# A decoder layer on one core: the order of calls written anew, the drain written out, four shared groups placed in it

**Profiler page.** The page is one execution under the profiler, slowest core; times in us unless marked ns, Lnnn a source line. Parts: engine busy times, 40 slices in busy tenths (PEclk is TensorE's granted clock), DMA queues, the critical chain, the costliest instruction groups (busy, mean ns, idle before and its releaser), DMA issues.

```text
span 767.5 us, 17191 instructions
## 1 busy us (share of the span) xinstructions
PE 643.1 (84%) x5461; PEld 491.3 (64%) x5504; DVE 445.0 (58%) x1166; ACT 466.9 (61%) x1102; POOL 462.6 (60%) x780
## 2 busy tenths in 40 slices
PE   1447789999999999999999999999860989999782
PEld 0213456767767767677677677767750878898762
DVE  1234556687777777877777768756643333333226
ACT  3024557869678677696786876866642346666620
POOL 5115547577777786777777767667534226666730
PEclk9956889999999999999999999999995899999987
DMA  8332343443524534345245353333103213332183
GB/s 244 79 68 55 85 129 83 125 110 101 145 60 134 142 84 138 103 106 150 57 133 142 84 139 95 88 101 102 51 29 89 57 44 83 91 86 80 39 217 112
DMA packets 70854, 77.94 MB, mean 102 GB/s; under 512 B 9298, under 2 KB 58343, under 8 KB 70640
## 3 DMA queue, kind: packets, MB, share of 16 engines
q1 hardware_dynamic: 66416, 68.39, 34.2%
q0 software_dynamic: 4352, 8.47, 3.2%
HBM read 54.30 MB, written 22.64 MB: 100 GB/s over the span
## 4 chain that ended last, share of the span: by engine, by line
PE 59%; DVE 14%; issue 9%; ACT 8%; POOL 5%; DMA 3%; SPq 1%; another core or an unknown queue 0%; POOLq 0%; ACTq 0%; DVEq 0%
PE banks L954 7%; PE banks L292 7%; PE banks L696 6%; PE banks L916 5%; PE banks L314 4%; PE banks L936 4%; PE banks L243 3%; DVE mx L1277 3%; PE banks L706 3%; PE banks L736 3%; PE banks L303 2%; POOL qk_r L1523 2%; PE banks L254 2%; ACT prob L1172 2%; DVE biased L1391 2%
## 5 line engine op out<-in xcount | busy, mean ns | idle before, releaser
L1172 ACT ACTIVATE prob<-banks 128x512 f32<-128x512 f32 x192 | 115.7, 603 | 54.9 <-PE banks L699 54.0
L696 PE MATMUL banks<-kst,qst 48*128 48x128 bf16 (+1 forms) x512 | 79.0, 257 | 41.2 <-DVE mx L1277 13.8
L1277 DVE TENSOR_REDUCE mx<-banks 128x2 f32<-128x512 f32 x128 | 88.0, 687 | 43.6 <-PE banks L706 41.8
L954 PE MATMUL banks<-info,xprobT 128*128 128x128 f32 (+1 forms) x832 | 105.7, 278 | 0.6 <-issue 0.6
L1585 POOL TENSOR_SCALAR_AFFINE_SELECT prob<-prob 128x256 f32<-128x256 f32 (+1 forms) x192 | 93.1, 492 | 21.6 <-ACT prob L1172 21.3
L954 PEld LDWEIGHTS banks<-info,xprobT 128*128 128x128 f32 (+1 forms) x832 | 99.1, 194 | 3.9 <-ACT xprobT L1060 2.8
L1610 POOL DMA_INDIRECT sorted_rows<-row,place x64 | 64.9, 1014 | 45.4 <-DVE place L1428 30.8
L1273 DVE TENSOR_REDUCE mx<-banks 128x4 f32<-128x512 f32 x64 | 44.1, 690 | 72.1 <-remote 40.9
L696 PEld LDWEIGHTS banks<-kst,qst 48*128 48x128 bf16 x512 | 29.9, 96 | 85.0 <-DVE mx L1277 26.1
L1060 ACT COPY xprobT<-banks 128x512 f32<-128x512 f32 (+2 forms) x128 | 64.7, 506 | 22.7 <-PE banks L936 22.7
L1306 DVE TENSOR_REDUCE xmax<-banks 128x1 f32<-128x896 f32 x64 | 62.6, 978 | 27.0 <-PE banks L916 17.3
(11 more groups left out here) (185 smaller groups left out, 1602.8 us busy)
## 6 DMA issues: line engine op xcount, KB each, us to landing
infoT<-in_ctxT SPq DMA_DIRECT2D x16, 800.5 KB, 6.3
info<-in_ctx SPq DMA_DIRECT2D x16, 448.0 KB, 4.4
kst<-k_stack SPq DMA_DIRECT2D x32, 192.0 KB
info<-in_ctx SPq DMA_DIRECT2D x16, 320.0 KB
q_parts<-parts SPq DMA_DIRECT2D x32, 96.0 KB, 2.6
k_stack<-parts SPq DMA_DIRECT2D x32, 96.0 KB, 2.8
qst<-q_parts SPq DMA_DIRECT2D x32, 96.0 KB
infoT<-sorted_rows SPq DMA_DIRECT2D x36, 65.0 KB, 1.8
```

Of the source, the lines that this page charges most:

```text
L696: pe.matmul(alpha_bank[:, c * w:(c + 1) * w], lhsT=q[:, h, qs], rhs=k[:, h, keys], start=(c == 0), stop=False, skip_group_check=True)
L954: mm = pe.matmul(ps[:, V_BANK, u * P:(u + 1) * P], lhsT=xprobT[hf][0:w, m - blocks[0], :], rhs=info[0:w, m, :], start=(m == blocks[0]), st ...
L1172: act.activation(prob[n % 2][:, kind * 512:(kind + 1) * 512], ps[:, G_BANK, :], ACT.Exp, scale=SCALE).then_inc(s["p_exp"], 1)
L1277: dve.tensor_reduce(mx[:, 1, h:h + 2, 0], bank.rearrange("p (c n) -> p c n", c=2), AX.X, ALU.max).then_inc(s["alpha_max"], 1)
```

**Starting point.**

| what | value |
|---|---|
| time, median of 3 runs | 770.32 us (767.13 to 770.47) |
| the profiled execution: its time, its span | 769.45 us, 767.5 us |
| mean granted TensorE clock | 0.942 |
| TensorE busy (matmul) | 643.1 us, 84% of the span |
| VectorE, ScalarE, GpSimd busy | 445.0, 466.9, 462.6 us |
| chain that ended last, by engine | TensorE 59%, VectorE 14%, issue 9%, ScalarE 8%, GpSimd 5%, DMA 3% |

**Task.**

```python
# x: (16, 256, 128), ctx: (16, 1601, 128), all fp32
x = x + attn(layernorm(x))         # 16 heads of width 8; scores times a tril mask, then softmax; then @ Wr + br
x = x + xattn(layernorm(x), ctx)   # q = x @ W.T + b; softmax(q @ ctx.T) @ ctx, one head of width 128
x = x + ffn(layernorm(x))          # top 2 of 8 experts by gate softmax, plus one shared expert
...
def _mlp(x, w1, w2, w3):
    h = jax.nn.silu(x @ w1.T) * (x @ w3.T)      # 128 -> 256 -> 128
    return h @ w2.T
...
y = sum over experts e of _mlp(xt, w1[e], w2[e], w3[e]) * combine[:, e:e+1]
z = _mlp(xt, sw1, sw2, sw3)                     # the shared expert
return y + z
```

**Patch.** The order of calls of `step(i)` is another on every engine, and it runs for i from -3 to B - 1. What is left of the last batches is written out call by call in `finish()`, and `shared(0, EARLY)` leaves `moe_rest` on all engines: its parts stand in `finish()` (on TensorE as `early_up` and `early_down`, in banks 5, 6 and 7). The casts of groups 4 and 5 (`shared_hi`, `shared_lo`) move from behind the sorted pairs into `finish()` too. The adds of the routed results stand among the last shared groups. The routed rows lie in HBM in another order, so that one partition's four rows of a group lie together; the load of x comes in three parts, and w2, the spare rows and two fills on GpSimd come later; two units of scores alternate between two banks in the first batch, and for the last.

```diff
-        STEPS = range(-3, B + 6)
+        STEPS = range(-3, B)
...
@@ TensorE
+            def early_up(g, z):
+                pe.wait_ge(s["x3_lo_done"], g + 1)
+                if 2 * g + z:
+                    pe.wait_ge(s["h_done"], 2 * g + z)
...
+                        mm = pe.matmul(ps[:, EARLY_BANKS[half_w], :], lhsT=a[:, E, w], rhs=b[g % 2], start=(n == 0), stop=(n == 2))
+                mm.then_inc(s["up_ps"], 1)
...
                 pe.wait_ge(s["x3_done"], 4 * B)
-                shared(0, EARLY)
                 pe.wait_ge(s["slots_done"], 1)
                 experts_of(0)
                 sorted_x(0)
...
+            def finish():
...
+                early_up(0, 0)
+                out_T(B - 1, 0)
...
+                cross_values(B - 1, 3)
+                early_up(2, 0)
+                early_up(2, 1)
+                norms_T(B + 3)
+                gate_logits(B + 3)
+                early_down(1)
+                early_up(3, 0)
+                early_down(2)
+                ranks(B + 3)
+                early_up(3, 1)
+                early_down(3)
@@ ScalarE: sorted pairs, then the other shared groups
                 sorted_y(PAIRS - 1)
-                shared_hi(EARLY)
-                shared_hi(EARLY + 1)
                 shared(EARLY, NGR)
@@ VectorE
             def rest():
-                slots()
-                shared(0, EARLY)
                 sorted_lo(0)
...
-                shared(EARLY, NGR)
-                for g in range(NGR):
+                for g in range(EARLY, NGR):
+                    for z in range(2):
+                        hidden(g, z)
+                    if g > EARLY:
+                        add_shared(g - 1)
+                    if g >= EARLY + 2:
+                        add_back(2 * (g - EARLY - 2))
+                        add_back(2 * (g - EARLY - 2) + 1)
+                add_shared(NGR - 1)
+                for g in range(2 * (NGR - EARLY - 2), NGR):
                     add_back(g)
@@ GpSimd
-                for g in range(2, EARLY):
-                    shared_lo(g)
                 for j in range(SLOTS):
                     sorted_home(j)
-                for g in range(EARLY, NGR):
+                for g in range(EARLY + 2, NGR):
                     shared_lo(g)
@@ the sync engine
-            home_tiles = dy.rearrange("(k t p) d -> p k t d", k=TOPK, p=P)
+            home_tiles = dy.rearrange("(k p t) d -> p k t d", k=TOPK, p=P)
...
-            sp.dma_start(xall[:, 2 * T:NT, :], xt[:, 2 * T:NT, :]).then_inc(s["x_in"], 16)
+                if i == -1:
+                    sp.dma_start(xall[:, 2 * T:4 * T, :], xt[:, 2 * T:4 * T, :]).then_inc(s["x_in"], 16)
+                elif i == 0:
+                    sp.dma_start(xall[:, 4 * T:NT, :], xt[:, 4 * T:NT, :]).then_inc(s["x_in"], 16)
```

More of the change, by code:

```diff
@@ L370, in shared @@
                     silu(g, 1)
-                    if g + 2 < NGR and g + 2 != EARLY and g + 2 != EARLY + 1:
+                    if g + 2 < NGR:
                         shared_hi(g + 2)
@@ L433, in add_shared @@
                 xg = xall[:, GT * g:GT * g + GT, :]
[L434 to L442, removed]
+                dve.tensor_tensor(xg, ps[:, Y_BANKS[1 if g < EARLY else g % 2], :].rearrange("p (t d) -> p t d", t=GT), xg, ALU.add).then_inc(s["shared_done"], 1)
             def add_back(g):
@@ L538, in decoder_kernel, with bank_of, gamma_bank_of @@
         UNITS = [(t, hf) for t in range(T) for hf in range(2)]
+        def bank_of(b, u):
+            return G_BANK if b == 0 and u % 2 else A_BANK
+        def gamma_bank_of(b, u):
+            return A_BANK if b == B - 1 and u % 2 else G_BANK
         @block.sync
@@ L628, in step, with rows_at @@
                 load_infoT(g)
+                load_info(j, 1)
                 write_parts(f, 1)
                 load_stack(f, 1)
-                blank_tails(l)
-                load_info(j, 1)
-                write_parts(f + 1, 0)
+                blank_tails(k)
+                later_inputs(i)
+            def finish():
+                load_info(B - 2, 0)
+                load_infoT(B - 1)
+                load_info(B - 2, 1)
+                load_info(B - 1, 0)
+                load_info(B - 1, 1)
+                blank_tails(B - 2)
             for i in STEPS:
                 step(i)
+            finish()
+            def rows_at(g):
+                return [sp.value_load(from_i[0:1, n:n + 1], min_val=0, max_val=SORTED - P) for n in range(GT * g, GT * g + GT)]
             sp.wait_ge(s["slots_done"], 2)
+            first = rows_at(0)
             sp.wait_ge(s["spare_out"], 16)
@@ L645, in _ @@
             for g in range(SLOTS // GT):
+                at = rows_at(g) if g else first
                 if g >= SB:
@@ L681, in scores @@
                         pe.wait_ge(s[f"stack{a}_in"], 64 * b + 64)
-                    after(pe, "alpha_max", 12 * b + u)
+                    after(pe, "alpha_max", 12 * b + u - (b == 0))
                 if live(old):
@@ L685, in scores @@
                         pe.wait_ge(s[f"mrows{a}_in"], 16 * old + 16)
-                    after(pe, "p_exp", 12 * old + u)
+                        pe.wait_ge(s["alpha_max"], 12 * old + 12)
+                    after(pe, "p_exp", 12 * old + u - (old == B - 1))
+                    if old == B - 1 and u == 1:
+                        pe.wait_ge(s["alpha_max"], 12 * B)
                 r, ro = rows_of(b, a), rows_of(old, a)
@@ L1004, in step, with finish @@
                 scores(i, 11)
+                ranks(i)
+                cross_scores(j, 0)
+                values(g, 2)
+                values(g, 3)
+                maxima_T(i)
+                cross_transposes(k, 3, 1)
+            def finish():
+                cross_values(B - 4, 3)
+                out_T(B - 2, 0)
+                cross_transposes(B - 3, 0, 0)
+                scores(B, 0)
+                scores(B, 1)
+                out_T(B - 2, 1)
+                cross_scores(B - 3, 1)
+                cross_transposes(B - 3, 0, 1)
+                scores(B, 2)
+                scores(B, 3)
+                cross_values(B - 3, 0)
+                cross_transposes(B - 3, 1, 0)
+                norms_T(B)
+                cross_scores(B - 3, 2)
+                scores(B, 4)
+                on_T(B)
+                cross_transposes(B - 3, 1, 1)
+                scores(B, 5)
+                scores(B, 6)
+                values(B - 1, 0)
+                out_proj(B - 2)
+                cross_scores(B - 3, 3)
+                cross_transposes(B - 3, 2, 0)
+                gate_logits(B)
+                values(B - 1, 1)
+                cross_transposes(B - 3, 2, 1)
+                cross_values(B - 3, 1)
+                cross_transposes(B - 3, 3, 0)
+                xn2_T(B)
+                scores(B, 7)
+                scores(B, 8)
+                cross_query(B - 2)
+                cross_values(B - 3, 2)
+                cross_scores(B - 2, 0)
+                cross_transposes(B - 3, 3, 1)
+                scores(B, 9)
+                scores(B, 10)
+                ranks(B)
+                cross_values(B - 3, 3)
+                cross_transposes(B - 2, 0, 0)
+                cross_scores(B - 2, 1)
+                cross_transposes(B - 2, 0, 1)
+                cross_values(B - 2, 0)
+                scores(B, 11)
+                cross_transposes(B - 2, 1, 0)
+                cross_scores(B - 2, 2)
+                values(B - 1, 2)
+                values(B - 1, 3)
+                cross_transposes(B - 2, 1, 1)
+                early_up(0, 0)
+                out_T(B - 1, 0)
+                cross_transposes(B - 2, 2, 0)
+                out_T(B - 1, 1)
+                cross_scores(B - 2, 3)
+                norms_T(B + 1)
+                cross_transposes(B - 2, 2, 1)
+                on_T(B + 1)
+                early_up(0, 1)
+                out_proj(B - 1)
+                cross_values(B - 2, 1)
+                gate_logits(B + 1)
+                cross_values(B - 2, 2)
+                cross_transposes(B - 2, 3, 0)
+                xn2_T(B + 1)
+                cross_transposes(B - 2, 3, 1)
+                cross_query(B - 1)
+                cross_values(B - 2, 3)
+                cross_scores(B - 1, 0)
+                early_down(0)
+                cross_scores(B - 1, 1)
+                cross_transposes(B - 1, 0, 0)
+                early_up(1, 0)
+                cross_transposes(B - 1, 0, 1)
+                cross_scores(B - 1, 2)
+                cross_transposes(B - 1, 1, 0)
+                ranks(B + 1)
+                cross_transposes(B - 1, 1, 1)
+                norms_T(B + 2)
+                cross_values(B - 1, 0)
+                cross_transposes(B - 1, 2, 0)
+                gate_logits(B + 2)
+                cross_scores(B - 1, 3)
+                cross_transposes(B - 1, 2, 1)
+                early_up(1, 1)
+                cross_values(B - 1, 1)
+                cross_transposes(B - 1, 3, 0)
+                ranks(B + 2)
```

(218 more changed lines are left out.)

199 lines of the change are left out of this document (93 added, 106 removed).

**Predicted.** The prediction took TensorE to set the pace of the steady stretch, busy 324.95 of 345 us, with idle time in the drain and end. Its sum was 770.3 - 3 - 15 + 3 - 7 - 6, about 742 us, between 727 and 757.

**After the run.** Faster: a run takes 5.2% less time than it did.

The kernel after takes 730.12 us, the median of ten runs (727.43 to 735.28), against 770.42 us of before. The ratio is 0.9484, with a 95% interval from 0.9458 to 0.9511. The profiled execution of after took 731.15 us, its span is 729.1 us, and its mean granted clock 0.971.

What follows compares the result with a forecast made beforehand.

Steps and rivals of the forecast that it cites:

- The groups: Four shared groups moved into the drain: 15 of their 21 us go, sorted pairs starting 6 us behind the last send.
- crowding the drain: In the drain, added casts, silus and products queue on engines the last batch's chain passes through: 3 us lost.
- The gap of TensorE behind the sorted pairs: Behind the sorted pairs, group 4's casts wait behind GpSimd's last sends; done in the drain, they save 7 us.
- The adds: At the end, half of VectorE's adds go among the shared groups: about 6 us saved if routed rows have landed.
- the term for filling and steady stretch: Filling and steady stretch together: the new order of calls wins 3 us, as TensorE sets the steady pace.

**Why the prediction was right, and where it missed.**

The change made the kernel 40.3 us faster, 770.42 to 730.12. Three parts of like size did it, and no single one is the cause.

- The four shared groups went into the drain, the stretch from the start of the last batch to GpSimd's last send of its rows: with them alone put back behind it the kernel takes 741.5 us in place of 730.1.
- The end was rearranged (casts ahead of the sorted pairs, adds among the late groups): with that alone the kernel before falls from 771.1 to 758.0 us.
- The steps were written in a new order, with later loads and with scores of the first batch alternating between two banks: with these and the rearranged end, but the groups in front of the sorted pairs, the kernel takes 743.6 us, and with the old steps 758.0.

Writing the drain out call by call gained nothing by itself: from where the pipeline begins batch 13 to the last send, 191.3 us pass with it and 191.5 with the new step list simply run to its end, both with the groups behind.

The forecast was 742 us, a gain of 28. Its terms, against the traces of before and after:

- The groups were forecast at 15 us, less 3 for crowding the drain. The time from the last send to the first sorted tile on TensorE shrank from 22.9 to 6.0 us, and 6 was the forecast. The charge of 3 us was wrong: the drain takes 131.5 us with the groups put back behind it and 131.8 with them in it. TensorE was busy for only 102.6 of 133.5 us there before, and is for 116.7 of 132.7 now.
- A cost stood in no term: the sorted pairs take 113.1 us in place of 109.5. They begin behind idle times of TensorE of 4.7, 2.1 and 1.5 us, and their first products take 0.63 us each up to about 597 us, later ones 0.39; the granted clock is 0.54 up to there, and 0.95 over the whole stretch. With the groups put back in front of the pairs the clock is 1.00 and they take 109.6 us. This cost and the charge that was not needed cancel almost wholly, which is luck.
- The gap of TensorE behind the sorted pairs was forecast at 7 us and gave 7.5: the casts were done in the drain, and TensorE doesn't stop.
- The adds were forecast at 6 us and gave 4.5, and the late groups 1.2 more at a clock of 1.00 in place of 0.92. That the new order of routed rows helps them is not shown: these loads land in a median 5.1 and 5.8 us after, and 5.1 and 5.6 before, though the packets of the hardware DMA queue fell from 66,416 to 60,672.
- The step that failed is the term for filling and steady stretch: 3 us forecast, 11.3 measured in the traces (4.7 up to where the pipeline begins batch 5, and 6.6 from there to batch 15). Of the 10.5 us by which the gain in the traces exceeds the forecast, these are 8.3. The prediction took TensorE as what sets the pace because it is busy for 94% of the time, and had no row for a single call. Rows were there: in the chain of waits of before, the gate's two products of 128x8 on VectorE (`biased`) stand in every steady step with 1.17 us, and they take 0.36 us in the drain. They wait for a subtraction on GpSimd (`info_lo`). And the third part into which VectorE splits the maxima of the scores (`mq`) takes 0.79 us in place of 0.19 beside GpSimd's addition of the bias (`xb`). Both lie on a loop from the gate over maxima and ranks to TensorE and back.

That loop was shown by moving just those two GpSimd calls in the kernel with the old order and the rearranged end: `biased` fell to 0.64 us, `mq` to 0.19, the step from 30.76 to 30.23 us, the time from 758.0 to 751.9. The ten steps from batch 5 to batch 15 take 302.3 us so, and 300.9, 301.7 and 303.1 us in three traces with the new order: the two waits account for the gain of the steady stretch as far as these traces can tell. Most steps of the new order take 29.9 us, and the first of the ten about 32. The 0.3 us by which most are shorter than 30.2 is of the size of the wait that `biased` keeps with the two calls moved (0.28 us); no run isolates it.

In the filling, the way from batch 0 to batch 5 is 3.2 us shorter than before. With the later loads put into the old order it was no shorter than without them. What is left is the order and the alternating banks, and the traces point at the banks: the maxima of batch 0 take 15.5 us from first to last in place of 20.4, and the second of its twelve units of scores on TensorE no longer waits 0.79 us for the maximum over the first. No run separates the two, so the cause of these 3.2 us stays open. The first batch starts 1.5 us sooner; with only the groups put back, which leaves the start as it is in the change, it was 0.5 us, so the traces do not show how much of this the change brought.

The Trainium skill, "SBUF — State Buffer", section "Who interferes with whom", says that a VectorE instruction with two inputs in SBUF contends with a GpSimd instruction that reads SBUF, and its summary of rules for kernel authors says that the one issued second waits until the first is done. The traces agree: `biased` and `mq` have two inputs in SBUF and end 0.19 and 0.05 us behind the GpSimd call that they overlap. `biased` starts 1.1 us behind that call; `mq` and its call start in the same 0.01 us, so for it the order is not to be seen.

**What to carry to other kernels.**

A stage that depends on little belongs in a drain of long chains through all engines: here four groups that had held TensorE for 21 us went into it for 0.3 us, and the price was a slower start of what came after, 3.6 us. A high busy share does not make an engine the pacemaker; look in the chain of waits for small operations that take longer there than elsewhere in the same trace, and move what they collide with. Casts that need nothing from a phase should stand ahead of it on an engine that the phase keeps busy to its end.

**What the runs showed of the hardware.**

Two VectorE products of 128x8 took 1.16 us together beside a GpSimd subtraction of 128x896, in ten of eleven steady steps of the kernel before, and 0.36 us in its drain. GpSimd paid nothing: the subtraction takes 2.08 us in the step of before that is shown, and 2.10 us in a step of after, where neither product overlaps it. And TensorE, which had been idle for 4.7, 2.1 and 1.5 us with little work between, was granted a mean clock of 0.54 in the first 10.5 us of the sorted pairs, close to the lower of its two levels (1.2 and 2.4 GHz), and 0.97 in the 9.7 us behind them.
